# Self-attention inside a fused two-layer kernel: small transposes share the banks of maxima and exponentials, a third bank for exponentials, and another order of TensorE's work in a step

### Which function is being tuned?

```python
xt = conv1d(x) + conv_b                      # kernel of 3, 128 -> 128 channels
q, k, v = split(xt @ wqkv.T + bqkv)          # 16 heads of 8
scores = einsum('bhqd,bhkd->bhqk', q, k) / sqrt(8)      # 512 x 512 for each of 2 x 16 heads
attn = softmax(scores)
ctx = einsum('bhqk,bhkd->bhqd', attn, v)
x1 = layernorm(xt + ctx @ wo.T + bo, ln1_g, ln1_b)
probs = softmax(x1 @ gate_w + gate_b)        # 8 experts
h = relu(einsum('bsd,edf->bsef', x1, w1) + b1)          # 128 -> 512 for each expert
moe = einsum('bse,bsed->bsd', probs, einsum('bsef,efd->bsed', h, w2) + b2)
out = layernorm(x1 + moe, ln2_g, ln2_b)
```

### Which lines change?

- The transposes of the maxima, and two small products of batch 0 ("turn" and "x1"), no longer use bank 7 but take a turn in the sequence of exponentials (`SLOTS_E`); that sequence now goes round three banks, 4, 5 and 7. ScalarE copies such a turn out in its place between exponentials.
- The turns of `pv` and the output product of batch 0 ("wo") take a turn in the sequence of pairs of maxima (`SLOTS_M`, banks 0/1 and 2/3), and VectorE reads them in its place between reductions. The last turns of `pv` and the logits and probabilities of batch 0 use bank 1, when the maxima are over.
- The order of TensorE in a step becomes: shifted score 0, pair of maxima, shifted score 1, [turn], shifted score 2, `pv` of the step before, pair of maxima, shifted score 3, [turn of maxima].
- ScalarE waits for `pv` of two steps back as before; the order of its copies of maxima and of the gate's pieces moves with the slots.

No arithmetic changes. The diff, without the gate's pieces and the lists of semaphores:

```diff
...
+        SLOTS_E = []
+        for step in range(-3, GROUPS):
+            if step >= 0:
+                SLOTS_E += [("scores", 4 * step), ("scores", 4 * step + 1)]
+            SLOTS_E += [{20: ("turn", 0), 24: ("x1", 0)}[step]] if step in (20, 24) else []
+            if step >= 0:
+                SLOTS_E += [("scores", 4 * step + 2), ("scores", 4 * step + 3)]
+            if step % 4 == 1 and (step + 3) // 4 < B * QUADS:
+                SLOTS_E.append(("max", (step + 3) // 4))
+        SLOTS_M = []
+        for step in range(-LEAD, GROUPS - LEAD):
+            SLOTS_M.append(("scores", 2 * (step + LEAD)))
+            if step >= 6 and step % 4 == 2:
+                SLOTS_M.append(("pv", step // 4 - 1))
+            if step == 21:
+                SLOTS_M.append(("wo", 0))
+            SLOTS_M.append(("scores", 2 * (step + LEAD) + 1))
+        LAST_PV = max(n for kind, n in SLOTS_M if kind == "pv")
+        def e_i(kind, n):
+            return SLOTS_E.index((kind, n))
+        def e_bank(kind, n):
+            return (4, 5, 7)[e_i(kind, n) % 3]
+        def m_i(kind, n):
+            return SLOTS_M.index((kind, n))
+        def m_bank(kind, n):
+            return 2 * (m_i(kind, n) % 2)
 
...
             def max_rows(it):
-                act.wait_ge(a_mt, it + 1)
+                act.wait_ge(a_s2, e_i("max", it) + 1)
                 if it >= 2:
                     act.wait_ge(a_mrow[it % 2], 32 * (it // 2))
-                act.activation(mrow[:, it % 2], ps[0:2 * MPARTS, 7, :].bitcast(BF16).rearrange("p (g t) -> p g t", g=2),
-                               ACT.Copy).then_inc(a_mc, 1)
+                act.activation(mrow[:, it % 2], ps[0:2 * MPARTS, e_bank("max", it), :].bitcast(BF16)
+                               .rearrange("p (g t) -> p g t", g=2), ACT.Copy).then_inc(a_exp, 1)
+            def exponential(n):
+                act.wait_ge(a_s2, e_i("scores", n) + 1)
+                if n >= NE:
+                    act.wait_ge(a_pv, n // 4 - 1)
+                act.activation(Eb[:, n % NE, :], ps[:, e_bank("scores", n), :], ACT.Exp, scale=SH ** -0.5)\
+                   .then_inc(a_exp, 1)
 
             def pv_copy(it):
                 act.wait_ge(a_pv, 4 * (it + 1))
-                if it >= 2:
-                    act.wait_ge(a_ott, it - 1)
...
-            for step in range(-1, GROUPS + 3):
+            for step in range(-3, GROUPS + 3):
                 if step >= 5 and step % 4 == 1:
                     pv_copy(step // 4 - 1)
-                if step - 1 in SIDE:
-                    gate(0, SIDE[step - 1])
-                if step == -1:
-                    max_rows(0)
+                if step in SIDE:
+                    gate(0, SIDE[step])
                 if 0 <= step < GROUPS:
-                    for j in range(4):
-                        if j == 0 and step % 4 == 2 and (step + 2) // 4 < B * QUADS:
-                            max_rows((step + 2) // 4)
-                        n = 4 * step + j
-                        act.wait_ge(a_s2, n + 1)
-                        if step >= 2:
-                            act.wait_ge(a_pv, step - 1)
-                        act.activation(Eb[:, n % NE, :], ps[:, 4 + n % 2, :], ACT.Exp, scale=SH ** -0.5).then_inc(a_exp, 1)
+                    exponential(4 * step)
+                    exponential(4 * step + 1)
+                    if step == 20:
+                        gate(0, "turn")
+                    elif step == 24:
+                        gate(0, "x1")
+                    exponential(4 * step + 2)
+                    exponential(4 * step + 3)
+                if step % 4 == 1 and (step + 3) // 4 < B * QUADS:
+                    max_rows((step + 3) // 4)
 
...
+            def to_act(kind, n):
+                if e_i(kind, n) >= 3:
+                    pe.wait_ge(a_exp, e_i(kind, n) - 2)
+                return e_bank(kind, n)
+            def to_dve(kind, n):
+                if m_i(kind, n) >= 2:
+                    pe.wait_ge(a_max, m_i(kind, n) - 1)
+                return m_bank(kind, n)
             def max_scores(g, p):
 
                 it, t = divmod(g, 4)
                 b, quad = divmod(it, QUADS)
-                a = 2 * g + p
                 if it % 2 == 0 and t == 0 and p == 0:
                     pe.wait_ge(stacked[b][quad // 2], 16 * 4)
-                if a >= 2:
-                    pe.wait_ge(a_max, a - 1)
+                bank = to_dve("scores", 2 * g + p)
                 for h in range(2):
                     rows = slice(HALF * h, HALF * h + MROW)
-                    mm = pe.matmul(ps[:, 2 * (a % 2) + h, :], Qst[rows, b, 2 * quad + p, t * P:(t + 1) * P],
+                    mm = pe.matmul(ps[:, bank + h, :], Qst[rows, b, 2 * quad + p, t * P:(t + 1) * P],
                                    Kst[rows, b, 2 * quad + p, :], start=True, stop=True)
                 mm.then_inc(a_s1, 1)
 
             def shifted_scores(g, j):
                 it, t = divmod(g, 4)
                 b, quad = divmod(it, QUADS)
-                n = 4 * g + j
                 if t == 0 and j == 0:
                     pe.wait_ge(a_mrow[it % 2], 32 * (it // 2 + 1))
-                if n >= 2:
-                    pe.wait_ge(a_exp, n - 1)
+                bank = to_act("scores", 4 * g + j)
                 rows = slice(HALF * (j % 2), HALF * (j % 2) + SROWS)
-                pe.matmul(ps[:, 4 + n % 2, :], Kst[rows, b, 2 * quad + j // 2, t * P:(t + 1) * P],
+                pe.matmul(ps[:, bank, :], Kst[rows, b, 2 * quad + j // 2, t * P:(t + 1) * P],
                           Qst[rows, b, 2 * quad + j // 2, :], start=True, stop=True).then_inc(a_s2, 1)
 
             def pv(g):
                 it, t = divmod(g, 4)
                 b, quad = divmod(it, QUADS)
-                pe.wait_ge(a_exp, 4 * g + 4)
+                pe.wait_ge(a_exp, e_i("scores", 4 * g + 3) + 1)
                 if g == 0:
                     pe.wait_ge(pv_zero, 1)
                 if t == 0 and it:
@@ -997,31 +1054,28 @@
 
             def max_turn(it):
                 pe.wait_ge(a_cut, 2 * (it + 1))
-                if it >= 3:
-                    pe.wait_ge(a_on, it - 2)
...
-                bank = ps[0:2 * MPARTS, 7, :].bitcast(BF16).rearrange("p (g t) -> p g t", g=2)
+                bank = ps[0:2 * MPARTS, to_act("max", it), :].bitcast(BF16).rearrange("p (g t) -> p g t", g=2)
                 for gg in range(2):
                     for t in range(TB):
                         last = pe.transpose(bank[:, gg, t * P:(t + 1) * P],
                                             Mst[:, it % 2, t, 2 * gg:2 * gg + 2, :].rearrange("p h n -> p (h n)"), identb[:])
-                last.then_inc(a_mt, 1)
+                last.then_inc(a_s2, 1)
 
             def pv_turn(it):
+
                 pe.wait_ge(a_ot, it + 1)
-                pe.wait_ge(a_mc, min(it + 3, B * QUADS))
-                if it:
-                    pe.wait_ge(a_on, it)
-
-                if it == QUADS + 2:
-                    pe.wait_ge(g_tc, 1)
+                if it <= LAST_PV:
+                    bank = to_dve("pv", it)
...
-            SIDE = {20: "turn", 21: "wo", 24: "x1", 25: "logits", 28: "probs"}
             for step in range(-LEAD, GROUPS + 3):
                 if 0 <= step + LEAD - C_STEP < 3:
@@ -1118,23 +1185,38 @@
                     pe.wait_ge(v_ev, B)
                     pe.wait_ge(qk_ev, 2)
-                for j in range(4):
-                    if j == 2 and step in SIDE:
-                        gate(0, SIDE[step])
-                    if step + LEAD < GROUPS and j % 2 == 0:
-                        max_scores(step + LEAD, j // 2)
-                    if 0 <= step < GROUPS:
-                        shifted_scores(step, j)
-                    if step in AHEAD and j % 2:
-                        hidden(AHEAD[step][j // 2])
+                if 0 <= step < GROUPS:
+                    shifted_scores(step, 0)
+                if step + LEAD < GROUPS:
+                    max_scores(step + LEAD, 0)
+                if 0 <= step < GROUPS:
+                    shifted_scores(step, 1)
+                if step in (20, 24):
+                    gate(0, {20: "turn", 24: "x1"}[step])
+                elif step == 21:
+                    gate(0, "wo")
+                elif 6 <= step <= 22 and step % 4 == 2 or step in (27, 30, 34):
+                    pv_turn(step // 4 - 1)
+                if step in AHEAD:
+                    hidden(AHEAD[step][0])
+                if 0 <= step < GROUPS:
+                    shifted_scores(step, 2)
                 if 1 <= step <= GROUPS:
                     pv(step - 1)
+                if step + LEAD < GROUPS:
+                    max_scores(step + LEAD, 1)
+                if 0 <= step < GROUPS:
+                    shifted_scores(step, 3)
+                if step >= -3 and step % 4 == 1 and (step + 3) // 4 < B * QUADS:
+                    max_turn((step + 3) // 4)
+                if step == 25:
+                    gate(0, "logits")
```

(169 more changed lines are left out.)

### What does the profiler show before the change?

The page is one execution under the profiler, slowest core; times in us unless marked ns, Lnnn a source line. Parts: engine busy times, 40 slices in busy tenths (PEclk is TensorE's granted clock), DMA queues, the critical chain, the costliest instruction groups (busy, mean ns, idle before and its releaser), DMA issues.

```text
span 497.4 us, 5579 instructions
## 1 busy us (share of the span) xinstructions
PE 403.3 (81%) x1936; PEld 216.7 (44%) x1936; DVE 306.8 (62%) x563; ACT 252.1 (51%) x495; POOL 79.7 (16%) x53
## 2 busy tenths in 40 slices
PE   3789998955787597757497887887999999999992
PEld 2576898424755287453121221232224444444341
DVE  5668886599658788454977777674024654373333
ACT  3755453697325567321157777766662334334330
POOL 6023450000024776200800000000000000000000
PEclk9999999975788899996759999998899999999997
DMA  7914000000000600065045000000011011101200
GB/s 248 248 42 160 10 1 0 1 0 1 1 0 1 170 0 2 1 171 83 1 128 128 2 1 3 2 2 1 2 64 43 1 50 36 43 22 42 64 0 21
DMA packets 24209, 22.31 MB, mean 45 GB/s; under 512 B 9151, under 2 KB 18885, under 8 KB 24181
## 3 DMA queue, kind: packets, MB, share of 16 engines
q1 hardware_dynamic: 23256, 20.94, 15.6%
q10 hardware_dynamic: 925, 1.02, 1.1%
HBM read 18.12 MB, written 3.70 MB: 44 GB/s over the span
## 4 chain that ended last, share of the span: by engine, by line
PE 56%; DVE 21%; ACT 9%; issue 5%; POOL 4%; DMA 3%; SPq 1%; ACTq 0%; DVEq 0%; POOLq 0%
PE ps L1083 12%; PE ps L1097 10%; PE ps L994 6%; PE ps L982 4%; DVE nm L1464 4%; PE ps L912 4%; ACT reg L727 3%; PE ps L875 3%; POOL reg L439 3%; PE ps L903 2%; PE ps L969 2%; PE ps L801 2%; DVE xn L1186 2%; PE ps L882 2%; PE ps L840 2%
## 5 line engine op out<-in xcount | busy, mean ns | idle before, releaser
L1464 DVE TENSOR_REDUCE nm<-ps 128x2 f32<-128x1024 f32 x64 | 75.0, 1218 | 19.8 <-PE ps L969 19.8
L727 ACT ACTIVATE reg<-ps 128x512 f32<-128x512 f32 x128 | 69.1, 592 | 29.1 <-PE ps L982 29.0
L1532 DVE TENSOR_TENSOR reg<-reg,ffnT 128x512 f32<-128x512 f32 x64 | 43.0, 691 | 55.8 <-ACT reg L709 41.2
L709 ACT ACTIVATE reg<-ps,cols 128x512 f32<-128x512 f32 x64 | 43.6, 688 | 54.6 <-PE ps L1083 54.6
L1083 PE MATMUL ps<-xT,wreg 128*128 128x512 f32 x128 | 62.7, 616 | 0.0
L1097 PE MATMUL ps<-reg,wreg 128*128 128x512 f32 x128 | 57.8, 594 | 0.0
L982 PE MATMUL ps<-prep,Kst 50*128 50x512 bf16 x128 | 37.3, 411 | 14.4 <-ACT reg L727 11.9
L420 POOL TENSOR_TENSOR reg<-reg,sr 128x1232 f32<-128x1232 f32 x16 | 35.9, 2248 | 39.1 <-DVE sr L1254 30.3
L912 PE MATMUL ps<-vreg,reg 128*128 128x128 f32 x320 | 38.1, 275 | 0.0
L912 PEld LDWEIGHTS ps<-vreg,reg 128*128 128x128 f32 x320 | 36.8, 192 | 0.2 <-issue 0.2
L1097 PEld LDWEIGHTS ps<-reg,wreg 128*128 128x128 f32 x128 | 23.9, 190 | 29.7 <-issue 28.5
(11 more groups left out here) (192 smaller groups left out, 564.4 us busy)
## 6 DMA issues: line engine op xcount, KB each, us to landing
ffnT<-probs_d SPq DMA_DIRECT2D x16, 256.0 KB, 3.2
wreg<-in_L_ffn_w SPq DMA_DIRECT2D x1, 2048.0 KB, 8.8
qk_stacks<-reg SPq DMA_DIRECT2D x8, 192.0 KB, 2.9
prep<-qk_stacks SPq DMA_DIRECT2D x8, 192.0 KB, 4.1
wreg<-in_L_xattn_w_q SPq DMA_DIRECT2D x2, 512.0 KB, 7.4
wreg<-in_L_xattn_w_k SPq DMA_DIRECT2D x2, 512.0 KB, 8.5
wreg<-in_L_xattn_w_v SPq DMA_DIRECT2D x2, 512.0 KB, 7.9
wreg<-in_L_xattn_w_o SPq DMA_DIRECT2D x2, 512.0 KB, 8.3
```

Source lines behind the costliest of these rows:

```text
L709: act.activation(hT[:, y % 2, c, :], ps[:, 2 + n % 2, :], ACT.Relu, bias=cols[:, y % E * EC + c:y % E * EC + c + 1]).then_inc(m_relu, 1)
L727: act.activation(Eb[:, n % NE, :], ps[:, 4 + n % 2, :], ACT.Exp, scale=SH ** -0.5).then_inc(a_exp, 1)
L1464: dve.tensor_reduce(nm[:, it % 2, 2 * p:2 * p + 2, t], ps[:, 2 * (a % 2):2 * (a % 2) + 2, :], AX.X, ALU.max, negate=True).then_inc(a_max, 1)
L1532: dve.tensor_tensor(hT[:, y % 2, c, :], hT[:, y % 2, c, :], pbc[:, y % PB], ALU.mult).then_inc(m_scaled, 1)
```

### How fast was the old version?

| what | value |
|---|---|
| time, median of 3 runs | 501.33 us (501.27 to 504.92) |
| profiled execution: time, span | 499.22 us, 497.4 us |
| busy share of the span | PE 81%, DVE 62%, ACT 51%, PE weight load 44% |

### What did the forecast say?

It took the engines' waits for each other to bound the attention, and VectorE next. Savings of 9, 1 and 4 us sum to 14, given as 501.3 - 14 = 487.5; about 1 us kept back makes 488.5, range 481.5 to 495.5.

### Faster or slower?

New time over old: 0.9714, so faster.

The changed kernel takes 487.08 us (median, 485.43 to 488.78), beside 501.3 us for the kernel before on the same chip: ratio 0.9714, 95% interval 0.9674 to 0.9754. The profiled execution has a span of 483.6 us against 497.4 us, 13.8 us less.

What follows compares the result with a forecast made beforehand.

Steps and rivals of the forecast that it cites:

- The engines take turns: Mid-attention: no engine is full; with two banks, per 3.07 us step, TensorE waits 0.47 us, ScalarE idles 0.92, VectorE 0.56.
- pv between scores 2 and 3: TensorE's order in a step: the third bank gives ScalarE work during pv, with a pair of maxima on either side.
- Turns out of bank 7: Attention, four steps: turns through bank 7 add time, a quad taking 13.66 us against 12.28 for four plain steps.
- VectorE binds next: Attention after the change: VectorE binds, with 4 x 2.36 = 9.4 us a quad and about 1 us for cuts and norms.
- The quad, 11.3 us: Four attention steps after the change: 11.3 us, 2.3 less, with roughly a fifth of a us a step for hand-overs included.
- steps 3 to 19: Middle of the attention, some four quads: 9 us saved.
- Nothing ahead of step 0, and 1 us in the first steps: Maxima ahead of step 0: nothing won, VectorE and convolution bind; first steps: 1 us, TensorE nearly binds at its lower clock.
- Steps 20 to 26, 4 us: Late attention steps, with batch 0's side work now in slots: about 28 us before, 4 us less after.
- The tail gives 1 us back: End of the attention: about 1 us of the gain kept back for waits, making 487.5 into 488.5 us.
- The way to a slower kernel: TensorE at its lower clock some ten steps more: 4.6 us a step against 3.4, about 510 us; slower by over 1%: 0.06.

### Why was the prediction right, and which step of it missed?

The prediction was 488.5 us (481.5 to 495.5); 487.08 us was measured, 14.2 us less than before. The main cause is the third PSUM bank for exponentials: with two banks in place of three, and nothing else changed, the kernel took 506.37 us. (The sum in the prediction has a slip: 501.3 - 14 is 487.3 and not 487.5.)

- **The engines take turns, and the third bank shortens that: shown.** With two banks in place of three, and nothing else changed, the ratio to the kernel before was 1.0102 (1.0033 to 1.0171), where the changed kernel has 0.9714, and a plain step took 3.08 us, with the old gap of 0.92 us on ScalarE. With three banks and TensorE's old order of scores, maxima and pv the kernel took 485.34 us and 2.58 us a step. By the ratios, the bank is worth 3.9% in the new order (1.0102 - 0.9714), some 19 us, and 3.3% in the old one (1.0033, with bank and order undone, less 0.9708), some 16 us; each ratio is known to about 0.7% or better. The Trainium skill (Perfetto Trace Analysis, Matmuls) says that independent matmul groups should rotate through different PSUM banks, so that the evacuation of one overlaps the matmuls of the next; the traces agree, and add that in this loop two banks still left ScalarE idle 0.92 us in 3.07.
- **pv between scores 2 and 3 as part of the gain: wrong.** The prediction credited the new place of pv together with the bank. With three banks the two orders can't be told apart by the kernel's time: ratios to the kernel before of 0.9714 (0.9674 to 0.9754) with the new, 0.9708 (0.9641 to 0.9774) with the old. In the traces a plain step takes 2.59 and 2.58 us, and a quad 11.69 us with the new order and 11.43 with the old.
- **Turns out of bank 7 as a gain: small by itself.** With the turns in slots among exponentials and maxima, but two banks and the old order, the quad (four steps) fell from 13.66 to 13.25 us, and the kernel took 503.45 us, ratio 1.0033 (0.9994 to 1.0073). What the slots do is to free bank 7 for the exponentials. A third bank without them wasn't tried, since no bank would be left for it.
- **VectorE binds next: wrong.** I had built a step of 2.6 us from 2.36 us of reductions and 0.2 us of hand-overs. The number held by luck, the reason did not. With reductions cut from 1.22 to 0.69 us each, the plain step stayed at 2.59 us. What sets it is a loop through three banks: from the start of exponential 3 to score 2 in the freed bank 0.65 us, to pv 0.32, to the pair of maxima 0.97, to score 3 0.23, to the next exponential 3 0.42: together 2.59. With two banks score 2 must wait for exponential 0 as well: 1.14 us instead of 0.65 from the start of exponential 3 to score 2, the same 1.94 us after it, and 3.08 in all. With pv moved ahead of score 2 the step fell only to 2.54 us, and that is again a loop of TensorE and ScalarE: from pv to score 2 0.98 us, to exponential 2 0.42, and over exponential 3 to the next pv 1.14.
- **The quad, 11.3 us: too low by 0.4.** It measured 11.69. Two steps of 2.59 and one of 2.85 (the copy of bank 6 lies between its exponentials) leave 3.66 us for the step that holds both the turn of the maxima and that of the outputs. Beside the reductions and hand-overs I had counted about 1 us a quad for VectorE's cuts and norms, where TensorE's two turns (0.61 and 0.63 us) and the copy lie on the path. So steps 3 to 19 gave 8.4 us (9.6 less 1.2, by the starts of the first exponentials) and not 9.
- **Nothing ahead of step 0, and 1 us in the first steps: 0.9 and 0.3.** The first exponential of step 0 starts 0.9 us earlier than in the kernel before. That can't be laid to the change: in the kernel with pv moved one place, which has the same program up to that point, it starts 1.4 us later than in the changed kernel (251.65 against 250.21). Steps 0 to 2 gave 0.3 us in this trace, and 1.3 us in that of the kernel with three banks and the old order.
- **Steps 20 to 26, 4 us: 3.8.** The size held. How much of it comes from the side work in slots is not shown: the kernel before had a granted clock of 0.91 from 325 to 341 us and 0.88 from 341 to 350, and the changed one 1.00 from 325 to 356.
- **The tail gives 1 us back: not borne out.** From the first exponential of step 27 to the end of the exponentials the lead grows from 13.3 to 13.7 us, and at the end of the span it is 13.8. TensorE is busy 19.58 of 20 us there, where it was busy 18.81 before. The experts are untouched.
- **The way to a slower kernel** (TensorE longer at its lower clock) didn't happen: the granted clock from 249 to 269 us was 0.78 after and 0.74 before, and 1.00 from 269 to 325 us.

The misses nearly cancelled, which is luck: ahead of step 0, in steps 0 to 2, 3 to 19 and 20 to 26, and after them, 0, 1, 9, 4 and -1 us were expected, 13 in all; 0.9, 0.3, 8.4, 3.8 and 0.4 came, 13.8 in all.

### What carries over to other kernels?

When two engines hand PSUM banks back and forth and a long matmul of the producer lies in between, follow the loop from the start of one read over the reuse of its bank to the start of the read one round later, and add its pieces from the trace. A bank more takes one read out of that loop, here 0.49 us of 3.08. A new order of the producer helps only if it takes something out of the loop that binds, and the waits that it leaves must be added up as well: here a pair of maxima came out of the loop and a second exponential came in, and of 0.22 us hoped for (2.59 to 2.37) only 0.05 came. A busy time near the step time is no proof that the engine binds: halve its work and look at the step. To compare two kernels point by point, take a point that the change doesn't move within its step. A bank held for rare small products can be won back by giving these a slot in the rotation. With only two banks such slots brought little or did harm: a quad of 13.25 us in the old order and 14.2 in the new, against 13.66.

### What was not expected of the hardware?

From the start of a 128x512 exponential to the score that reuses its bank it is 0.65 us, while back-to-back exponentials follow each other every 0.52 us: four in a row take 2.06 us (2.16 with two banks). The time of an exponential as the profile lists it, 0.59 to 0.60 us, is what a dependent instruction waits for; the spacing of 0.52 is what a full ScalarE would need. A step counted with 0.52 or 0.54 alone comes out too short, as it did in my estimate of 2.5 us for the old order with three banks, which measured 2.58. Two scores of 50 rows each whose rows lie in different halves of the array show as one stretch of 0.38 us, no longer than a single one (0.39); the Trainium skill (TensorE: Matmul & The Clock Gate, Part 3 on packing small matmuls) tells of such matmuls running at the same time, and the trace agrees.
